# A VectorE cast visited at a stride, and spectrum evacuation moved within ScalarE's step

### What does this kernel compute?

```python
def dht2d(x, is_inverse=False):
    X = jnp.fft.fft2(x)
    h = X.real - X.imag
    ...
def _gn(v, G=16, eps=1e-5):          # group norm, 2 channels a group
    g = v.reshape(B_, G, C_ // G, H_, W_)
    m = jnp.mean(g, axis=(2, 3, 4), keepdims=True)
    s = jnp.var(g, axis=(2, 3, 4), keepdims=True)
    return ((g - m) / jnp.sqrt(s + eps)).reshape(v.shape)
...
# x: (16, 32, 256, 256) float32
# _L0_conv_ref: dht2d, 64 x 64 modes kept, mixed over channels, inverse dht2d
x = x + _L0_conv_ref(_gn(x), L0_conv_weight, L0_conv_bias)
# _L1_conv_ref: sign of input and weights, 3x3 conv, batch norm, relu
x = x + _L1_conv_ref(_gn(x), L1_conv_weight, ...)
```

### What does the change do?

DVE's cast of two channels into g_hi names the same elements in another order: the innermost index runs over the two channels, 512 elements apart, and the outer one over the 512 elements. In ACT's step the evacuation of the spectrum (s_high) comes last instead of between the two y_high. DVE's s_low and the store of the spectrum take a unit that is one step older, and the pipeline has one more step at its end.

```diff
-        run = pipeline(UNITS, JOBS, OVER_W + 1)
+        run = pipeline(UNITS, JOBS, OVER_W + 2)
...
-                    nc.vector.tensor_copy(g_hi[:, k % 2, 0:HI_DVE, :], xin[:, k, 0:HI_DVE, :]).then_inc(hi_dve, 1)
+                    nc.vector.tensor_copy(g_hi[:, k % 2, 0:HI_DVE, :].rearrange("p c w -> p w c"),
+                                          xin[:, k, 0:HI_DVE, :].rearrange("p c w -> p w c")).then_inc(hi_dve, 1)
...
-                    if there(OVER_W + 1):
-                        s_low(*at(OVER_W + 1))
+                    if there(OVER_W + 2):
+                        s_low(*at(OVER_W + 2))
...
                         y_high(*at(OVER_H + 1), 0, wait=there(OVER_H + 1 + 2 * UNITS))
-                    if there(OVER_W + 1):
-                        s_high(*at(OVER_W + 1))
-                    if there(OVER_H + 1):
                         y_high(*at(OVER_H + 1), 1, wait=False)
                     if there(NORM):
                         norm(*at(NORM))
                         high(*at(NORM), wait=there(NORM + 2))
-                    if there(OVER_W + 1) and at(OVER_W + 1)[2] == UNITS - 1:
-                        store(*at(OVER_W + 1)[:2])
+                    if there(OVER_W + 1):
+                        s_high(*at(OVER_W + 1))
+                    if there(OVER_W + 2) and at(OVER_W + 2)[2] == UNITS - 1:
+                        store(*at(OVER_W + 2)[:2])
```

### What did one profiled run look like?

The page is one execution under the profiler, slowest core; times in us unless marked ns, Lnnn a source line. Parts: engine busy times, 40 slices in busy tenths (PEclk is TensorE's granted clock), DMA queues, the critical chain, the costliest instruction groups (busy, mean ns, idle before and its releaser), DMA issues. The chain is left out here.

```text
span 2146.9 us, 63345 instructions
## 1 busy us (share of the span) xinstructions
PE 1473.8 (69%) x25430; PEld 1064.2 (50%) x25430; DVE 1724.6 (80%) x2817; ACT 1298.7 (60%) x1187; POOL 743.5 (35%) x308
## 2 busy tenths in 40 slices
PE   0046766767657674444967888788888888888886
PEld 0046665666656664444964444444444444444443
DVE  7699988989889992211348999899898989989886
ACT  1577867878688882111225676566666656667665
POOL 0068877888778882000011110111210112121000
PEclk9987777777678877555888999899899999989998
DMA  7976656656565647777248999999999999999999
GB/s 314 354 253 207 219 189 208 201 190 216 196 209 190 221 161 245 240 258 240 83 144 186 312 311 322 302 310 317 295 330 291 320 306 303 320 293 325 311 324 290
DMA packets 193971, 552.99 MB, mean 258 GB/s; under 512 B 34720, under 2 KB 69664, under 8 KB 157856
## 3 DMA queue, kind: packets, MB, share of 16 engines
q1 hardware_dynamic: 164000, 405.61, 60.6%
q10 hardware_dynamic: 29696, 143.31, 19.3%
HBM read 346.56 MB, written 168.96 MB: 240 GB/s over the span
## 5 line engine op out<-in xcount | busy, mean ns | idle before, releaser
L430 POOL TENSOR_TENSOR g_lo<-x_or_w,g_hi 128x2048 f16<-128x2048 f32 x128 | 519.6, 4081 | 0.7 <-DVE g_hi L371 0.6
L1171 PE MATMUL c_ps<-whole,taps 128*32 128x512 bf16 x3120 | 418.2, 399 | 95.6 <-DMA split<-whole 86.5
L1171 PE MATMUL c_ps<-split,taps 128*32 128x512 bf16 (+2 forms) x3168 | 418.8, 392 | 0.0
L1032 DVE SCALAR_TENSOR_TENSOR y<-w_ps,out_scale,y 128x512 f32<-128x512 f32 x512 | 359.5, 739 | 66.2 <-PE w_ps L1143 60.6
L941 POOL TENSOR_TENSOR zin<-z_raw,nothing 128x1024 f16<-128x1024 f16 (+1 forms) x45 | 148.3, 3323 | 716.8 <-DMA z_raw<-zfreq 716.8
L1084 ACT ACTIVATE whole<-y,cut_now 128x2048 bf16<-128x2048 f32 x128 | 256.7, 2005 | 230.9 <-DVE y L1032 149.2
L1090 ACT ACTIVATE act_out<-c_ps,bn_shift,inv 128x1024 f32<-128x1024 f32 x256 | 305.8, 1196 | 102.0 <-PE c_ps L1171 71.8
L525 PE MATMUL y_ps<-bh,g_hi 128*128 128x68 f16 x4096 | 291.6, 222 | 94.7 <-POOL g_lo L430 62.9
L1039 DVE SCALAR_TENSOR_TENSOR y<-act_out,cols,y 128x1024 f32<-128x1024 f32 x256 | 338.4, 1323 | 20.7 <-ACT act_out L1090 12.7
L1143 PE MATMUL w_ps<-iw,zrow 128*128 128x256 f16 (+1 forms) x2048 | 299.5, 288 | 45.7 <-issue 31.3
L525 PEld LDWEIGHTS y_ps<-bh,g_hi 128*128 128x128 f16 x4096 | 274.4, 116 | 105.1 <-POOL g_lo L430 68.4
(11 more groups left out here) (79 smaller groups left out, 1913.2 us busy)
## 6 DMA issues: line engine op xcount, KB each, us to landing
x_or_w<-x SPq DMA_DIRECT2D x128, 1024.0 KB, 5.3
y<-x SPq DMA_DIRECT2D x512, 256.0 KB, 6.8
out<-y ACTq DMA_DIRECT2D x512, 256.0 KB, 6.6
x_or_w<-w_pairs SPq DMA_DIRECT2D x64, 512.0 KB, 7.2
split<-whole SPq DMA_DIRECT2D x96, 258.0 KB, 8.3
s<-spec SPq DMA_DIRECT2D x64, 260.0 KB, 4.7
wt<-w SPq DMA_DIRECT2D x8, 2048.0 KB, 22.8
w_pairs<-w_piece SPq DMA_DIRECT2D x16, 1024.0 KB, 4.1
```

Of the source, the lines that this page charges most:

```text
L430: nc.gpsimd.tensor_tensor(g_lo[:, k % 2, half_of(h), :], xin[:, k, half_of(h), :], g_hi[:, k % 2, half_of(h), :], ALU.subtract).then_inc(l ...
L1032: nc.vector.scalar_tensor_tensor(out=s, in0=w_ps[q % 2][:, :, :], scalar=out_scale[:, :], in1=s, op0=ALU.mult, op1=ALU.add).then_inc(y_don ...
L1171: ins = nc.tensor.matmul(c_ps[q][32 * r:32 * r + 32, to:to + m, :], taps[lanes, r, kx, :], tile[lanes, b:b + m, kx:kx + W], start=kx == 0, ...
```

### How long did it take before?

| | us |
|---|---|
| Time, median of 3 runs | 2152.1 (2143.68 to 2156.0) |
| Profiled execution: time, span | 2149.74, 2146.9 |
| Busy: TensorE, VectorE, ScalarE, GpSimd | 1473.8, 1724.6, 1298.7, 743.5 |
| g_lo (line 430), mean of one, 128 times | 4.081 |
| rstd (line 419) and shift (line 421), one of each | 1.01 and 0.20 |
| DVE cast g_hi (line 371), 300 to 900 us: least, median, most | 0.676, 2.653, 4.150 |
| From one rstd to the next: ordinary step, step with the negation, loop turn | 10.06, 11.84, 16.1 |
| From 463.89 to 554.13, 8 steps | 90.24 |
| 500 to 700 us: busy DVE, POOL, ACT, PE of 200 us | 182.50, 166.74, 157.61, 130.95 |
| granted TensorE clock, share of DMA there | 0.78, 0.62 |

### What was predicted before the run?

VectorE and GpSimd were taken to pace each other in the forward stage; a pair of images falling from 90.2 to 83 or 84 us gave 48 to 56 us over eight pairs; 48 taken off: 2104 us, range 2088 to 2140.

### What happened to the run time?

The edit cost 4.6% of the run time.

The changed kernel takes 2243.78 us (median of 4 runs, 2235.99 to 2248.48) against 2147.89 us for the kernel before in the same comparison: a ratio of 1.0456, 95% interval 1.0425 to 1.0487. It is slower by 96 us. The prediction was 2104 us, range 2088 to 2140.

A forecast was written before the change was run, and what follows sets the result against it.

The forecast's parts named there:

- VectorE's last operations and GpSimd's subtraction take turns and pace the forward stage: Forward stage, ordinary step: the cast waits for GpSimd's subtractions, power follows total; cycle 8.13 + 0.55 + 0.16 + 1.2, with hand-overs 10.06 us.
- The strided cast would not wait for GpSimd: VectorE's cast into g_hi: only the short contiguous form waits for GpSimd's tensor operation to end; strided, it should not.
- The strided cast would take 1.2 us, the statistics' time for as many elements: VectorE's cast into g_hi: one element per clock like the statistics, 4.83 us for 8 x 512, so 1.2 us for 1,024.
- strongest way to slower: Cast into g_hi: strided visit costs 2.4 ns an element, 2.5 us; pair 92.7 us, kernel about 2173 us; slower 0.05.
- 83 or 84 us a pair: Forward stage: a pair of images, eight steps, falls to this from 90.2 us; eight pairs give 48 to 56 us.
- The step with the negation is 12.5 us of VectorE's work, and a lag of GpSimd absorbs it: Forward stage: VectorE 12.5 us with negation, 8.7 without; four steps 38.6 against GpSimd's 37.6; GpSimd's lag mostly absorbs the long step.
- The 3.85 us taken for the negation: VectorE's step in the forward stage: subtracted as the negation's time, leaving 7.3 us without cast and negation.
- The new order costs and brings nothing: ACT's step: the s_ps wait leaves the normalisation's front, which doesn't end the step; the extra step costs a few us once.
- TensorE's stall at the loop turn stays: Forward stage: the stall of 6.69 us once in eight steps is TensorE's and remains after the change.

### Why was the prediction wrong?

The forecast was 2104 us, 48 us faster; the kernel took 2243.8 us, 96 us slower than before. The main cause of the measured outcome: the cast's writes, 2-byte elements that jump 1,024 bytes at every element, take 2.7 us where 0.55 to 0.68 us were enough, and the cast still waits for GpSimd's operation to end, so all of the added 2.1 us stands between GpSimd's last subtraction and its next power. With the strided cast alone the kernel took 2244.9 us against 2142.1; with the contiguous cast and all the rest of the change, 2139.3.

- **VectorE's last operations and GpSimd's subtraction take turns and pace the forward stage.** This held. The cast ended 0.54 to 0.56 us after GpSimd's subtraction whenever it had been issued during one, and GpSimd's power waited for it. With 2.1 us put into this place, ordinary steps grew from 10.06 to 12.1 us.
- **The strided cast would not wait for GpSimd.** This step failed, and it turned the sign. After the change each cast that waited ended 2.62 to 2.75 us behind the subtraction, in place of 0.55: a wait of the same kind, with a longer cast behind it. The wait belongs to the copy, not to contiguous elements: a copy that read at the stride and wrote adjacent elements still waited, and one that alternated between the channels in runs of four did too. A reduction over one element, casting the same contiguous data, took 1.20 us and never waited. The Trainium skill, VectorE: DVE Perf Modes, What auto-detection actually checks, gives the condition for a VectorE mode that uses two ports at once as: one source, both sides in SBUF, "outermost non-unit dims both even or equal". By that rule this mode stays when the 512 positions are the outer index, and the traces agree: the copy waited in every order tried. The Trainium skill, SBUF — State Buffer, Who interferes with whom, says that a VectorE operation in this mode is blocked until GpSimd's ends where GpSimd's was issued first, and that a reduction isn't; the 0.55 and 2.7 us after GpSimd's end and the 1.20 us of the reduction agree.
- **The strided cast would take 1.2 us, the statistics' time for as many elements.** This failed too: 2.73 us at the least, with nothing beside it. I took the speed of the statistics, which write six numbers for 512 read. The cost comes with jumping writes: reading at the stride and writing adjacent elements took 0.69 us. The size had been named as the strongest way to slower (2.5 us, 2173 us in all), but without the wait; with the wait kept, the kernel took 2244. (By the terms that gave 83 or 84 us a pair, that case comes to some 93.5 us and not 92.7, about 2178 us; it changes nothing here.)
- **The step with the negation is 12.5 us of VectorE's work, and a lag of GpSimd absorbs it.** The run with the reduction as cast, which had just the durations assumed, shows that this would have failed by itself: a pair of images took 88.5 to 88.9 us with a stalled turn for 83 or 84, and the kernel 2126.2 us against 2142.1, a gain of 16 us in the medians where 48 were expected. The 3.85 us taken for the negation were mostly a wait. The four operations take 1.54 us with no subtraction of GpSimd beside them; issued beside one, the first of them ended 0.31 or 0.32 us after it, in the kernel before and with the reduction alike. That leaves GpSimd idle 3.00 us in such a step, 6.0 in a pair. Only a lead by a whole subtraction would hide it, and VectorE issued the negation 1.5 to 3.3 us before the subtraction's end. Why the lead stays small is argued from the waits and not tested: the average that VectorE waits for comes behind a transform that waits for GpSimd.
- **The new order costs and brings nothing.** This held: with it alone the ratio was 0.9993 (0.9973 to 1.0014). ScalarE's wait for s_ps went and a wait for y_ps of 82.3 us came.
- **TensorE's stall at the loop turn stays.** It did where the cast stayed short: with the new order alone five of seven turns lasted 15.2 to 16.2 us. With the long cast it did not: the turns lasted 12.1 to 12.3 us and one 13.8, little or nothing above an ordinary step, as TensorE's pauses were shorter (12.6 us in five for 22.4) and the longer cast ran in what was left of them. Without that the loss would have been larger: 63 steps at 2.07 us are 130, and the forward stage grew by 102.5 us.

### What carries over to other kernels?

A wait that one form of an operation had wasn't ended by another order of its elements: look in the trace for an operation of another form that runs beside the blocker, and use that form. Before an operation is visited at a stride, price its writes, above all for narrow elements; a run of four adjacent elements per jump already made it free. Do not take a recorded duration for work: hold the row against the same operation where nothing runs beside it, as 3.9 us of negation held 1.5 us of work. Before counting on one engine's lead to absorb a long step, follow the waits of its last operation: here they led back through TensorE to the very engine that it was to run ahead of (read from the waits, not tested by a run).

### What did the runs show of the hardware?

- The copy of 1,024 elements took 0.68 us contiguous and 0.69 us when each 4-byte read lay 2,048 bytes from the last. When each 2-byte write lay 1,024 bytes from the last as well, it took 2.73 us; in runs of four elements on both sides, 0.68 us. In the one-element reduction each element costs 4.72 us / 1,024 = 4.6 ns, against 1.20 us / 1,024 = 1.2 ns contiguous. The Trainium skill, Vector Engine (DVE) Microarchitecture Reference, Measured stream behaviour on trn2, has 1.71 ns a column for 4-byte writes that jump by 4 KiB; that is another width and jump, and for the case here the measurement decides.
- In the copy the strided elements cost 2.7 us, in the reduction 4.7. Why the copy is cheaper no run shows.
- Two forms of VectorE operation waited for GpSimd's subtraction to end: the copy that casts (it ended 0.54 to 0.56 us after it) and the fp16 negation of 1,088 elements (0.31 or 0.32 us after it, 0.44 us long when nothing ran beside it).
- The reduction over an axis of one element is a cast of 1,024 elements in 1.20 us that ran beside GpSimd's subtraction without waiting, and the subtraction's pace stayed (8.12 us for two, as before 8.13).
